# Inner attention: value matmuls ahead of the scores of the same step in TensorE's order

### What is the reference?

```python
q, k, v = split((shift_token(x)) @ wqkv)            # 1024 -> 3 x 512
q = l2norm(q) * qs; k = l2norm(k) * ksc
q, k = rotary_xpos(q, k)
# windows of 512 queries; keys: own window and the one before
sim = einsum('bhwid,bhwjd->bhwij', q * 8.0, k)
mask = (i < j) | (i > j + 512) | (j == -1)
attn = softmax(where(mask, -max, sim))
o = einsum('bhwij,bhwjd->bhwid', attn, v)
x = x + o @ wo
```

### Which lines change?

In the loop over the steps the call of `values` is moved ahead of the call of `scores`. Every matmul, operand, buffer and wait stays as it was; the other engines' programs are the same.

```diff
         for it in range(NG + 2):
+            if it >= 3 and it % 2 == 1:
+                values(it // 2 - 1)
             if it < NG:
                 scores(it)
-            if it >= 3 and it % 2 == 1:
-                values(it // 2 - 1)
             for u, c0, c1 in parts.get(it, []):
                 unit(*u, c0, c1)
```

### What did one profiled run look like?

The page is one execution under the profiler, slowest core; times in us unless marked ns, Lnnn a source line. Parts: engine busy times, 40 slices in busy tenths (PEclk is TensorE's granted clock), DMA queues, the critical chain, the costliest instruction groups (busy, mean ns, idle before and its releaser), DMA issues. The chain is left out here.

```text
span 4190.2 us, 80230 instructions; the slowest of 8 cores (4156.6 to 4190.2 us)
## 1 busy us (share of the span) xinstructions
PE 3940.9 (94%) x27712; PEld 1621.8 (39%) x27712; DVE 1501.4 (36%) x2397; ACT 2054.6 (49%) x2857; POOL 1043.8 (25%) x983
## 2 busy tenths in 40 slices
PE   6999999999988999789999999989997999999999
PEld 2333333222223333334444444433333344444444
DVE  2432222221114655522323232245554234252523
ACT  2578899999994555422323132135554122231320
POOL 1000000000004655522121111254545122222322
PEclk9999999999998999899999999988998999999999
DMA  6221110101213233485555555532334956565542
GB/s 120 61 57 27 52 52 22 42 12 42 47 42 121 81 106 108 128 182 98 141 76 156 78 139 84 123 94 86 122 107 116 194 100 157 79 176 82 165 71 91
DMA packets 209628, 401.50 MB, mean 96 GB/s; under 512 B 52064, under 2 KB 87008, under 8 KB 207968
## 3 DMA queue, kind: packets, MB, share of 16 engines
q1 hardware_dynamic: 149088, 271.56, 20.5%
q0 software_dynamic: 60160, 124.81, 19.7%
HBM read 420.15 MB, written 100.93 MB: 124 GB/s over the span
## 5 line engine op out<-in xcount | busy, mean ns | idle before, releaser
L449 ACT ACTIVATE a_pt<-ps_s 128x1024 bf16<-128x1024 f32 (+1 forms) x1088 | 1037.8, 997 | 164.1 <-PE ps_s L380 91.8
L1485 PE MATMUL ps_s<-c_hn,mem_a 128*128 128x512 bf16 x3712 | 823.5, 380 | 5.9 <-DMA mem_a<-w 5.9
L1485 PEld LDWEIGHTS ps_s<-c_hn,mem_a 128*128 128x128 bf16 x3712 | 363.1, 98 | 445.1 <-issue 11.6
L1049 ACT ACTIVATE b_pt<-ps_s 128x1024 bf16<-128x1024 f32 (+1 forms) x304 | 306.8, 1009 | 365.4 <-PE ps_s L958 365.1
L374 PE MATMUL ps_s<-a_qt,a_kt 64*128 64x512 bf16 (+3 forms) x2304 | 419.2, 368 | 55.8 <-ACT a_pt L449 52.4
L1597 ACT ACTIVATE c_glu<-ps_s,small 128x512 f32<-128x512 f32 x224 | 153.2, 687 | 587.8 <-PE ps_s L1485 587.7
L1328 POOL DMA_DIRECT2D mem_a<-w x344 | 182.6, 535 | 1023.4 <-PE ps_s L1485 753.8
L1485 PE MATMUL ps_z<-c_hn,mem_a 128*128 128x512 bf16 x1792 | 406.0, 380 | 0.0
L1665 DVE SCALAR_TENSOR_TENSOR c_h<-ps_s,small,c_glu 128x512 bf16<-128x512 f32 (+1 forms) x240 | 180.1, 751 | 618.2 <-PE ps_s L1485 575.6
L1498 PE MATMUL ps_s<-c_w,c_h 128*128 128x512 bf16 x1760 | 386.1, 379 | 0.0
L401 PE MATMUL ps_z<-a_pt,a_vt 128*32 128x512 bf16 (+3 forms) x4608 | 329.2, 367 | 0.4
(11 more groups left out here) (146 smaller groups left out, 4466.2 us busy)
## 6 DMA issues: line engine op xcount, KB each, us to landing
mem_a<-w POOLq DMA_DIRECT2D x344, 256.0 KB, 4.5
b_xr<-x SPq DMA_DIRECT2D x64, 512.0 KB, 8.2
x<-b_xr SPq DMA_DIRECT2D x64, 512.0 KB, 3.2
mem_b<-x SPq DMA_DIRECT2D x128, 256.0 KB, 5.4
c_y<-x SPq DMA_DIRECT2D x64, 512.0 KB, 5.5
a_y<-resid SPq DMA_DIRECT2D x32, 512.0 KB, 8.1
x<-a_y SPq DMA_DIRECT2D x32, 512.0 KB, 2.9
mem_b<-xT SPq DMA_DIRECT2D x32, 512.0 KB, 10.5
```

The lines of the kernel that those rows point to most:

```text
L449: s.activation(pt[:, it % 4, :, lo:512], ps_s[it % 2][:, :, lo:512], AF.Exp, scale=0.125).then_inc(e_done, 1)
L1049: s.activation(pt[:, it % 4, :, lo:512], ps_s[:, :, lo:512], AF.Exp, scale=8.0).then_inc(e_done, 1)
L1485: inst = t.matmul(ps[n % 6][:, :], w1_s[:, w % NW, c, :], hn[:, c, h * 512:(h + 1) * 512], start=(c == 0), stop=(c == NC - 1))
```

### How long did it take before?

| what | value |
|---|---|
| time, median of 3 runs | 4180.86 us (4176.74 to 4621.69) |
| the profiled execution's own time | 4191.76 us |
| its span, slowest core | 4190.2 us |
| spans of the 8 cores | 4156.6 to 4190.2 us |
| TensorE matmul busy | 3940.9 us (94%) |
| ScalarE busy | 2054.6 us (49%) |
| VectorE busy | 1501.4 us (36%) |
| GpSimd busy | 1043.8 us (25%) |
| first inner attention, from its first scores | 1352.8 to 1797 us |
| granted TensorE clock, mean over the span, cores of each die | 0.986 and 0.978 |

### What did the forecast say?

TensorE was taken as the bound over most of an inner attention, exponentials being covered by projections. The terms -13 - 3 + 5 = -11 us took 4180.9 to 4170 us, range 4161 to 4182 us.

### Faster or slower?

New time over old: 1.0065, so slower.

| what | before | after |
|---|---|---|
| times, us | 4173.0, 4176.7, 4180.9 | 4203.1, 4205.3 |
| ratio of the two | 1 | 1.0065, 95% interval 1.0036 to 1.0095 |
| span of the profiled execution, slowest core | 4190.2 us | 4203.8 us |
| first inner attention, first scores to last values, mean of 8 cores | 445.7 us | 457.7 us |

On cores 0 to 3 that second attention took 438.3 to 441.2 us, and after, on all cores, it takes 449.0 to 456.7 us. Each inner attention thus lost 12 to 14 us, which is all but about 2 us of the loss of 27.

A forecast was written before the change was run, and what follows sets the result against it.

The forecast's parts named there:

- one change of tile shape less in each round: Rounds ahead of an inner attention's last block: each loses one of six tile shape changes, 0.10 us; -13 us over both layers.
- shorter waits for exponentials: At a block's two group ends the denominators' logarithm runs earlier on ScalarE, cutting TensorE's waits for exponentials; -3 us in all.
- a barer last block: Last block: values and transposes cover the same exponential, odd one barer, +2 us a layer; with the last values' wait, +5 together.
- ScalarE's take behind a later exponential: Odd steps: exponential 0.77 us later delays taking projections, holding banks back; 58 us, less 13, about 4226 us; thought unlikely.
- three banks rotate: Projection banks: the reason given for thinking it unlikely that a later take by ScalarE holds a bank back in each round.
- The part for the last values: Last block of each inner attention: the last values now wait for the last exponential, under 1 us a layer.

### Why was the prediction wrong?

The forecast was 4170 us, a gain of 11, from three terms: one change of tile shape less in each round (-13), shorter waits for exponentials (-3), and a barer last block (+5). The kernel became 0.65% slower, 4203.1 and 4205.3 us against 4173.0 to 4180.9. The change of shape was priced rightly; a cost that the prediction named and put at nothing outweighed it.

**The main cause.** With the values in front of the odd step's scores, everything that ScalarE does in that step starts later. It takes finished QK projections out of their banks only behind that step's exponential, and VectorE works in order behind the take. So VectorE comes later to the copies that free the value banks (once for every four heads of a block) and to the W additions that free the projection banks: at one such point the copies started 3.6 us after the banks were complete, 2.3 us before the change. At the same time the next group's values come sooner after these scores, since they too moved in front of theirs. TensorE's waits for the copies went from 0 to 16.6 us and those of QK projections for a W addition from 4.0 to 14.2 us. A kernel that changed ScalarE's order alone shows it: with the finished projections taken ahead of the exponential, the changed kernel took 4172.1 us (a single time) instead of 4203.1, the two waits fell to 0.8 and 0.0 us, and a block of the attention (blocks 1 to 5) went from 56.0 to 53.3 us. The same early take in the kernel before gave only 1.2 us a block (55.1 to 53.9), so 1.5 of the 2.7 us belong to the changed order. The Trainium skill, PSUM — Partial Sum Buffer, section Engine vs sequencer instructions, says that the queues of ScalarE and VectorE are strictly first in, first out; the trace agrees: VectorE stood idle 4.25 us for a take, and for the last 2.4 us of them the data of the copy behind it was complete.

**The step that failed.** The prediction named this mechanism, ScalarE's take behind a later exponential, as the way to a slower kernel, and then put it at nothing: "I think it unlikely, since three banks rotate". Three banks don't help. The waiting values use other banks than the three that rotate, freed by copies behind the same in-order queue; and a W unit's bank was already waited for by 0.49 us before, in block 3, so there was no slack left: that wait became 1.45 us. The price named for it (58 us, before the 13 were taken off) was too high, since most rounds have nothing waiting on the late take; it measured 26.8 us of idle time (16.6 and 10.2).

**The change of shape: right in price, not seen in the time.** Over blocks 1 to 5 the way from masks to values cost 0.11 us beyond the matmuls' columns and masks to projections 0.02 us, so 0.09 us for the change that a round no longer has. It was forecast as 0.10. Counted over the blocks ahead of the last, the matmuls without their waits became 13 us shorter in both layers, as forecast. It shortened blocks only where ScalarE keeps up: with the early take in both kernels, the order of TensorE alone makes blocks 1 to 5 0.6 us shorter each (53.9 to 53.3), and with the late take this is buried. In the whole kernel even that is not seen: with the early take the old order took 4157.8 to 4173.5 us, and the new order, the last block left as it was, 4162.0 to 4177.5.

**Waits for exponentials: right in sign, too small.** They fell from 32.4 to 26.6 us over both layers, 5.8 us where 3 were forecast; ahead of the last block alone they fell by 8.5 us, and in it they rose. That it is the same ScalarE queue shows in the kernel in which only the first values of every four heads were put back behind the scores: no waits for copies, but 50.1 us for exponentials and still 4200.1 to 4203.2 us.

**The last block: about right in sum, one part not.** It went from 56.5 to 59.7 us in layer 0 and from 56.3 to 59.9 in layer 1, 3.2 and 3.6 us where "+2" and "under 1" were forecast. The four steps with transposes grew by 0.4, 0.5, 1.8 and 1.5 us (layer 0, medians), since values and transposes now stand behind the same scores; the odd steps before the last two gave back 0.9 and 0.2. The part for the last values cost nothing. Rows of TensorE after, core 0:

```profile
1801.93 0.39 PE L951 MATMUL ps_s<-b_qt,b_kt 64*128 64x384 bf16 x4
...
1803.97 0.39 PE L951 MATMUL ps_s<-b_qt,b_kt 64*128 64x128 bf16 x4 [0.89 <-ACT b_pt L1049]
...
1806.02 0.39 PE L951 MATMUL ps_s<-b_qt,b_kt 64*128 64x128 bf16 x4
...
1810.10 0.39 PE L951 MATMUL ps_s<-b_qt,b_kt 64*128 64x256 bf16 x4
...
1812.15 0.62 PE L982 MATMUL ps_z<-b_pt,b_vt 128*32 128x256 bf16 x16 [0.89 <-ACT b_pt L1049]
```

and before, core 0:

```profile
1790.18 0.39 PE L951 MATMUL ps_s<-b_qt,b_kt 64*128 64x128 bf16 x4 [0.89 <-ACT b_pt L1049]
...
1794.28 0.40 PE L951 MATMUL ps_s<-b_qt,b_kt 64*128 64x256 bf16 x4 [0.89 <-ACT b_pt L1049]
...
1796.32 0.62 PE L982 MATMUL ps_z<-b_pt,b_vt 128*32 128x256 bf16 x16
```

Without transposes a round takes 4.1 us in either order (1806.02 - 1801.93 and 1794.28 - 1790.18): each step is 2.04 us, scores and exponential in turn. The last values do wait 0.89 us for the last exponential, but they start 2.05 us behind the last scores, as they did before (2.04). With the old order in the last block alone it took 58.0 and 57.4 us in the two layers, and the kernel still 4200.3 us (a single time): a small part, not the cause. Why only about 2 of the 3.2 to 3.6 us came back stays open.

**The sum, corrected.** Idle time alone counts too little: a matmul's recorded duration is longer than its distance to the next (0.38 against 0.216 us for one of 512 columns), so that much of each wait is hidden in it. I therefore count the distance of two starts beyond the shortest that the same pair of matmuls takes in blocks 1 to 5 of these kernels; an estimate, from all cores (before, second layer: cores 0 to 3). Ahead of the last block, both layers together: waits for copies +21 (with the change of shape that they now cover taken off), waits for W additions +11, changes of shape -13, waits for exponentials -10, and two terms that the prediction did not name. In block 6 TensorE now also waits for ScalarE to read the banks of transposes and of a QK projection, +7 (idle: 3.8 us more for transposes, 2.3 for the projection); the early take removes the one for the projection and leaves those for transposes, which it does not move. And +2 remains, most of it in block 0, where the clock fell. That makes +18 us, and the last block adds 7: 25 us, where 24 to 26 are measured in the two attentions.

### What carries over to other kernels?

Moving work on the bounding engine moves the moment at which every other engine gets its input. Before pricing such a move, follow the in-order queues behind it: find what stands in them between the input that now comes later and the release that the bounding engine needs next, and compare that with the distance on the bounding engine, which may have shrunk too. A queue that takes a finished result only behind an operation with a later input is the first thing to reorder along with the move; here that turned 56.0 us a block into 53.3. Try that reordering on the old kernel as well: here it gave 55.1 to 53.9 us a block there, and the whole kernel, 4157.8 to 4173.5 us, was then no slower than with the move.

### What was not expected of the hardware?

A wait of about 2 us on TensorE was followed by a lower granted clock. In block 0 after, core 0, the values wait 2.27 us for the copies; TensorE, which was at the full clock of 2.4 GHz, had been busy for 0.76 of 3 us, and the stretch behind it was granted 0.58, that is mostly 1.2 GHz. Busy times by stretch of 3 us (TensorE, weight loads, VectorE, ScalarE, GpSimd, then the granted clock, DMA share and GB/s):

```profile
1375.00:1378.00 3.00, 3.00 (x21) 1.29 (x20) 1.75 (x4) 2.76 (x6) 2.71 (x3) 1.00 0.00 0
1378.00:1381.00 3.00, 0.76 (x4) 0.14 (x2) 1.76 (x5) 0.78 (x1) 2.80 (x3) 1.00 0.00 0
1381.00:1384.00 3.00, 2.77 (x22) 1.11 (x23) 2.87 (x5) 0.09 (x1) 3.00 (x2) 0.58 0.03 5
```

Scores to masks take 0.54 us there instead of 0.33 us. The kernels in which this wait is shorter or gone point to it as the cause: over block 0 of the second attention the mean granted clock was 0.97 to 0.98 before (cores 0 to 3), 0.935 to 0.942 after, and 0.97 to 0.98 again both with the early take and with only the first values of every four heads put back. Blocks 1 to 5, with waits of up to 1.55 us, keep a granted clock of 1.00 on every core.

In block 0 GpSimd too is in the way, busy 2.80 of those 3 us: VectorE's shuffle there waits 1.23 us for GpSimd's rotation. The early take does nothing for that, and it brought block 0 only part of the way back (43.9 to 42.5 us); that GpSimd is the reason is not shown.
